# First attention of a gated Flamingo block: exponential read from the score banks with a bias column, weight casts at a later place

## The chip, the cores and the metric

One core of a Trainium2 chip runs the whole program. The metric is the device time of one execution in microseconds; a kernel's time is the median of its runs. TensorE (PE) multiplies matrices into PSUM, VectorE (DVE) and ScalarE (ACT) read PSUM and SBUF, GpSimd (POOL) works on SBUF, and SyncE (SP) issues the transfers. Each engine runs its own instructions in order and waits on semaphores for the others.

## The reference, cut to what matters

Two layers of gated cross-attention, each followed by a gated mixture of experts, over 64 batches of 64 tokens with 128 features. The change touches the first attention alone:

```python
# x: context, latents: tokens; 2 heads of 64; mask (b, 64), True = kept
xn = layernorm(x, ln_x_g, ln_x_b);  ln = layernorm(latents, ln_l_g, ln_l_b)
q = ln @ W_q
kv = jnp.concatenate([xn @ W_kv, ln @ W_kv], axis=1)        # 64 context + 64 latent rows
k, v = (kv[..., :INNER], kv[..., INNER:])
qn = rmsnorm(q, q_gamma) * SCALE;  kn = rmsnorm(k, k_gamma)
sim = jnp.einsum('bhid,bhjd->bhij', qn, kn)
sim = jnp.where(full_mask[:, None, None, :], sim, neg)
attn = jax.nn.softmax(sim.astype(jnp.float32), axis=-1)
out = jnp.einsum('bhij,bhjd->bhid', attn, v)
return out @ W_out + b_out
...
x = x + jnp.tanh(g_xattn[0]) * _L0_xattn_ref(ctx_1024, _layernorm(x, axis=-1), ...)
x = x + jnp.tanh(g_ffn[0]) * _L0_ffn_ref(_layernorm(x, axis=-1), ..., Wg, bg, Wu, bu, Wd, bd)
```

The weights Wg and Wu of the first experts (16 experts, 128 x 256 each) are used there as a sum of a rounded part and a rest; both parts are made during the first attention.

## The kernel before

The program has four stages, one after the other. `stage_attention0` is the first. It walks over 8 octets of 8 batches; `walk` calls each engine's `body(o)` for o = -1, 0, ..., 7, and the order of the statements in `body` is the order of that engine's instructions. A body has a core part (the attention of octet o) and a head part (projections, norms and turned keys of octet o + 1), interleaved. The two are joined by semaphores: `need(engine, sem, n)` waits until sem has reached n.

An octet's way through the engines, with the lines of the code. VectorE makes x_hat and ctx_hat, four calls each (L825, L830). TensorE turns them into the bank psX (L1037, L1039) and makes the scores of the octet before in psS: a row of mask biases, then one matmul for each batch (L1051, L1054), in two halves of four batches. ScalarE scales psX into kv_in, lat (which lies in oT) and kv_in (L942, L944, L946). TensorE projects K and V of the first four batches into psK (L1061), q into psX (L1064), and, when ScalarE has copied psK (L965), K and V of the other four (L1069), which ScalarE copies at L979. VectorE takes the negated maximum of each half of the scores (L865), adds it to the scores and writes the shifted scores to `pr`, named probs (L867); ScalarE takes the exponential in place, one call a half (L958, each with 128 x 512 elements); VectorE sums the rows and inverts the sums (L872, L874); GpSimd multiplies (L739). TensorE turns the probabilities (L1077), ScalarE copies them (L984), TensorE multiplies with V into psS (L1084), ScalarE copies the attended values to oT (L1000, L1001), and TensorE projects them (L1093). VectorE adds the result to x one body later (`finish`, L805, L2364 to L2367).

Beside this VectorE squares and sums k and q (L889, L891), ScalarE takes the square root (L989), and VectorE clamps (L894, on the tile rms), inverts (L896) and scales k and q to kn and qn (L898, L902). TensorE turns them (L1099, L1104) and ScalarE writes kT and qT (L1005, L1009). Exponential and square root use different tables of ScalarE, so each octet has two table loads (at L958 and L989).

The weights are made in the same bodies: ScalarE casts two experts of Wg and Wu to the rounded part (L976, semaphore w_hi, between the copy of q and the second copy of psK), and GpSimd subtracts it from the raw weight (L749), behind the multiplication by the inverse sums and the addition of the gated bias to x (L745). In the last octet GpSimd also scales the first normalised rows of the next stage (L754, L756).

Of the kernel before, what the change touches and what calls it, by code (L numbers as in the profile page):

```python
# [14 lines left out]
F32 = mybir.dt.float32  # L15
# [3 lines left out]
ALU = mybir.AluOpType  # L19
ACT = mybir.ActivationFunctionType  # L20
AX = mybir.AxisListType

P = 128
# [19 lines left out]
def need(eng, sem, count):  # L43

    if isinstance(count, int) and count <= 0:
        return
    eng.wait_ge(sem, count)
# [12 lines left out]
def has_core(o):  # L60
    return not (isinstance(o, int) and o < 0)


def has_head(o):
    return not (isinstance(o, int) and o >= OCTETS - 1)
# [11 lines left out]
def over(ap, n, at):  # L77

    ap = ap.unsqueeze(at)
    shape = list(ap.shape)  # L80
    shape[at] = n
    return ap.to_broadcast(shape)
# [524 lines left out]
def stage_attention0(c):  # L607
# [3 lines left out]
    with ExitStack() as ctx:  # L611
# [44 lines left out]

        names = ("wq_loaded cols_loaded mask_loaded ctx_bn ctx_aggr inv_a inv_b inv_done bias_a "
                 "mask_ready gam_ready gbout_ready zeroed ones_ready x_hat ctx_hat tx kv_in kv_proj kv_copied q_proj "
                 "q_copied squared sum_sq root root_max root_inv kn qn kt qt kT_ready qT_ready sim neg_max shifted "
                 "exped row_sum row_inv probs_normed pt probsT av oT_ready out_proj x_biased x_new bn aggr "  # L660
                 "slots_loaded vecs_loaded slot_bn slot_aggr slot_gb slot_hat slot_tx slot_T slot_hi slot_lo "
                 "w_loaded w_hi wd_loaded gates_loaded gates_ready ident_zeroed ident_ready x_bn "
# [44 lines left out]
        @block.gpsimd  # L707
        def _(pool):
            pool.memset(c.ident[:], 0.0).then_inc(s["ident_zeroed"], 1)
            pool.wait_ge(s["ident_zeroed"], 1)  # L710
            pool.affine_select(out=c.ident[:], in_=c.ident[:], compare_op=ALU.not_equal, fill=1.0, base=0,
                               pattern=[[-1, P]], channel_multiplier=1).then_inc(s["ident_ready"], 1)
            pool.memset(ones[:].bitcast(F32), 0.0).then_inc(s["ones_ready"], 1)
            pool.memset(bias[:].bitcast(F32), 0.0).then_inc(s["ones_ready"], 1)
            pool.wait_ge(s["ones_ready"], 2)
            pool.memset(ones[0:1, :].bitcast(F32), 1.0).then_inc(s["ones_ready"], 1)
            for i in range(2):

                pool.memset(qT[i][:], 0.0).then_inc(s["zeroed"], 1)
            pool.wait_ge(s["cols_loaded"], 16 * 9)  # L720
            pool.tensor_scalar(gam[:, 0:1], gam_raw[:], float(DH) ** -0.5, None, ALU.mult).then_inc(s["gam_ready"], 1)
            pool.wait_ge(s["gates_ready"], 1)
            pool.tensor_scalar(gbout[:], bout[:], c.gates[:, 0:1], None, ALU.mult).then_inc(s["gbout_ready"], 1)

            pool.wait_ge(s["mask_loaded"], 16)
            pool.tensor_scalar(bias[0:1, :], mask_raw[:], -MASKED, MASKED, ALU.mult, ALU.add
                               ).then_inc(s["mask_ready"], 1)
            pool.wait_ge(s["vecs_loaded"], 48)
            pool.tensor_scalar(slot_gb[:], slot_cols[:, 0:2], slot_cols[:, 2:3], None, ALU.mult
                               ).then_inc(s["slot_gb"], 1)  # L730
            pool.wait_ge(s["gbout_ready"], 1)

            def body(o, par):
                if has_core(o):

                    for g in range(2):
                        need(pool, s["row_inv"], 2 * o + g + 1)
                        r = half_of(g)
                        pool.tensor_tensor(pr[:, r, :], pr[:, r, :], over(rs[:, r], P, 2), ALU.mult  # L739
                                           ).then_inc(s["probs_normed"], 1)  # L740
                if has_core(o):

                    need(pool, s["x_hat"], o + 1)
                    xo = c.x[:, bass.ds(4 * o, OP), :]
                    pool.tensor_tensor(xo, xo, over(gbout[:], OP, 1), ALU.add).then_inc(s["x_biased"], 1)  # L745
                    for n, (raw, (hi, lo)) in enumerate(((w0.gate_raw, w0.gate), (w0.up_raw, w0.up))):
                        need(pool, s["w_hi"], 2 * o + n + 1)
                        r = bass.ds(2 * o, 2)
                        pool.tensor_tensor(lo[:, r, :], raw[:, r, :], hi[:, r, :].bitcast(F32), ALU.subtract)  # L749

                if o == OCTETS - 1:
                    pool.wait_ge(s["norm_loaded"], 32)
                    pool.wait_ge(s["first_hat"], 1)
                    pool.tensor_tensor(ready.xn[:], xh[:], over(ready.ng[:], OP, 1), ALU.mult).then_inc(s["first_scaled"], 1)  # L754
                    pool.wait_ge(s["first_scaled"], 1)
                    pool.tensor_tensor(ready.xn[:], ready.xn[:], over(ready.nb[:], OP, 1), ALU.add  # L756
                                       ).then_inc(s["first_normed"], 1)

            walk(pool, body)

        @block.vector
        def _(dve):
# [46 lines left out]
            def body(o, par):  # L809
# [48 lines left out]
                    finish(o - 1)  # L858
                if has_core(o):

                    need(dve, s["pt"], o)
                    for g in range(2):
                        r = half_of(g)
                        need(dve, s["sim"], 2 * o + g + 1)
                        dve.tensor_reduce(nmax[:, r], S[:, r, :], AX.X, ALU.max, negate=True).then_inc(s["neg_max"], 1)  # L865
                        need(dve, s["neg_max"], 2 * o + g + 1)
                        dve.tensor_tensor(pr[:, r, :], S[:, r, :], over(nmax[:, r], P, 2), ALU.add  # L867
                                          ).then_inc(s["shifted"], 1)
                    for g in range(2):
                        r = half_of(g)  # L870
                        need(dve, s["exped"], 2 * o + g + 1)
                        dve.tensor_reduce(rs[:, r], pr[:, r, :], AX.X, ALU.add).then_inc(s["row_sum"], 1)  # L872
                        need(dve, s["row_sum"], 2 * o + g + 1)
                        dve.reciprocal(rs[:, r], rs[:, r]).then_inc(s["row_inv"], 1)  # L874
# [46 lines left out]
        def _(act):  # L921
# [13 lines left out]
            def body(o, par):  # L935
# [16 lines left out]
                if has_core(o):  # L952
                    if isinstance(o, int) and o == 0:
                        act.wait_ge(s["slot_lo"], 1)
                    for g in range(2):
                        r = half_of(g)
                        need(act, s["shifted"], 2 * o + g + 1)
                        act.activation(pr[:, r, :], pr[:, r, :], ACT.Exp).then_inc(s["exped"], 1)  # L958
                if has_head(o):

                    need(act, s["kv_proj"], 2 * h + 1)
# [5 lines left out]
                    need(act, s["qn"], h)  # L967
                    need(act, s["squared"], 3 * h)
                    act.copy(q[:], X[:, 0:OP, :]).then_inc(s["q_copied"], 1)
                if has_core(o):  # L970

                    if isinstance(o, int) and o == 0:
                        act.wait_ge(s["w_loaded"], 32)
                    for raw, (hi, lo) in ((w0.gate_raw, w0.gate), (w0.up_raw, w0.up)):
                        r = bass.ds(2 * o, 2)
                        act.copy(hi[:, r, :], raw[:, r, :]).then_inc(s["w_hi"], 1)  # L976
                if has_head(o):
                    need(act, s["kv_proj"], 2 * h + 2)
                    act.copy(kv[1 - par][:, OB // 2:OB, :], K[:]).then_inc(s["kv_copied"], 1)  # L979
# [13 lines left out]
                if has_core(o):  # L993

                    need(act, s["av"], o + 1)
                    need(act, s["out_proj"], o)
                    if o == OCTETS - 1:
                        act.wait_ge(s["first_tx"], 1)
                        act.copy(ready.lnT[0][:], X[:, 0:OP, :].rearrange("p t n -> p (t n)")).then_inc(s["first_hi"], 1)
                    act.copy(oT[0:DH, :, :], S[0:DH, :, 0:SEQ])  # L1000
                    act.copy(oT[DH:P, :, :], S[DH:P, :, SEQ:P]).then_inc(s["oT_ready"], 1)  # L1001
                if has_head(o):
                    need(act, s["kt"], h + 1)
                    need(act, s["sim"], 2 * (h - 1))
                    act.activation(kT[1 - par][:], X[:], ACT.Identity, scale=gam[:, 1:2]).then_inc(s["kT_ready"], 1)  # L1005
                    need(act, s["qt"], h + 1)
                    for hd in range(HEADS):
                        r = slice(hd * DH, (hd + 1) * DH)
                        last = act.activation(  # L1009
                            qT[1 - par][r, :, hd * SEQ:(hd + 1) * SEQ],  # L1010
                            K[r, 0:2, :].rearrange("p a (t n) -> p (a t) n", n=SEQ),
                            ACT.Identity, scale=gam[r, 0:1])
                    last.then_inc(s["qT_ready"], 1)
# [11 lines left out]
        def _(pe):  # L1025
# [3 lines left out]
            def body(o, par):  # L1029
# [47 lines left out]
                        last = pe.transpose(T[:, b, :], pr[:, b, :], c.ident[:])  # L1077
                    last.then_inc(s["pt"], 1)
                if has_core(o):
                    need(pe, s["shifted"], 2 * o + 2)  # L1080
                    for b in range(OB):
                        if b % (OB // 2) == 0:
                            need(pe, s["probsT"], 2 * o + 1 + b // (OB // 2))
# [1332 lines left out]
```

## Time and profile before

| | us |
|---|---|
| median of 3 runs | 1596.72 (1596.07 to 1596.75) |
| the profiled execution | 1593.58 |
| its span in the trace | 1591.9 |
| TensorE, VectorE, ScalarE, GpSimd busy | 1415.7, 1104.6, 957.2, 538.8 |

The span is what the trace covers from the first to the last instruction; the execution's own time is a little longer. Busy times are sums over the whole program and overlap. The first attention runs from the start to about 191 us. A timeline row gives the start, the duration, the engine, the line, the operation with the tile written and the tiles read, and how many instructions in a row it joins; what stands in brackets is how long the engine idled before it and what ended that.

### The profile page before, as it was taken

The numbers are of one execution on the slowest core, as the hardware profiler recorded it, in microseconds if no ns is written. First come the engines' busy times: TensorE is split into PE (matmuls) and PEld (weight loads), VectorE is DVE, ScalarE is ACT, GpSimd is POOL, SyncE is SP. The second block draws the span as 40 slices with busy tenths as digits, with TensorE's granted clock in tenths as the row PEclk, the third lists the DMA queues.
The fourth block names the chain that finished last, engine by engine and source line by source line (L and its number), as shares of the span: only waits on it lengthen the run. The fifth ranks groups of instructions, "written<-read, shape, count | busy, mean of one in ns | idle before, by whom it ended". The sixth has DMA issues, their size and how long they took to land. (4 is left out here: it accounts for less than half of the span.)

```text
span 1591.9 us, 33228 instructions
## 1 busy us (share of the span) xinstructions
PE 1415.7 (89%) x11869; PEld 1176.5 (74%) x11869; DVE 1104.6 (69%) x2588; ACT 957.2 (60%) x1531; POOL 538.8 (34%) x517
## 2 busy tenths in 40 slices
PE   2777579989999999999999999987999999868885
PEld 1666468878888888888888888876777777646774
DVE  7889576666666766766667666554689999945445
ACT  2788466656666666666666666645666656434452
POOL 2333332232232322322323222212224444544554
PEclk9999799999999999999999999999999999988898
DMA  8200100099970000000000000013000000022226
GB/s 229 58 4 1 36 20 1 2 150 178 42 87 2 1 1 1 2 1 2 1 1 1 1 2 1 2 28 94 1 27 11 15 16 15 23 63 59 70 82 184
DMA packets 124850, 60.43 MB, mean 38 GB/s; under 512 B 41817, under 2 KB 120113, under 8 KB 124562
## 3 DMA queue, kind: packets, MB, share of 16 engines
q1 hardware_dynamic: 120146, 48.92, 16.9%
q0 software_dynamic: 4544, 9.38, 1.8%
q8 instruction: 100, 1.64, 0.4%
q14 instruction: 60, 0.49, 0.1%
HBM read 28.84 MB, written 29.44 MB: 37 GB/s over the span
## 5 line engine op out<-in xcount | busy, mean ns | idle before, releaser
L1410 ACT ACTIVATE gelu<-psG,b_cols 128x512 f32<-128x512 f32 x256 | 176.3, 689 | 174.2 <-PE psG L141 153.6
L1510 PE MATMUL psDown<-w_down,hidden 128*64 128x128 f32 x4096 | 252.0, 276 | 0.6 <-DVE expert_out L1295 0.6
L1289 DVE SCALAR_TENSOR_TENSOR hidden<-psU,b_cols,gelu 128x512 f32<-128x512 f32 x256 | 188.8, 746 | 78.0 <-ACT gelu L1410 51.8
L1510 PEld LDWEIGHTS psDown<-w_down,hidden 128*64 128x64 f32 x4096 | 220.9, 137 | 18.4 <-DVE expert_out L1295 9.0
L1295 DVE TENSOR_TENSOR expert_out<-psDown,b_down 128x512 f32<-128x512 f32 x128 | 87.9, 687 | 148.9 <-PE psDown L1510 148.6
L1242 POOL TENSOR_TENSOR combine_sum<-combine_sum,combineT 128x512 f32<-128x512 f32 x48 | 61.5, 1281 | 346.6 <-ACT combineT L1424 346.6
L1271 POOL TENSOR_TENSOR dispatchT<-dispatchT,dispatch_inv 128x512 f32<-128x512 f32 x64 | 67.7, 1059 | 231.8 <-DVE dispatch_inv L1390 231.8
L1766 POOL TENSOR_TENSOR probs<-probs,row_sum 128x512 f32<-128x512 f32 x64 | 66.4, 1037 | 166.0 <-DVE row_sum L1866 165.4
L139 PE MATMUL psU<-slots_hi,w_up_hi 128*128 128x512 f32 x256 | 103.0, 402 | 10.8 <-DVE hidden L1289 10.7
L139 PE MATMUL psG<-slots_hi,w_gate_hi 128*128 128x512 f32 x256 | 103.2, 403 | 1.8 <-ACT max_c_row L1465 0.7
L141 PE MATMUL psU<-slots_hi,w_up_lo 128*128 128x512 f32 x256 | 100.5, 393 | 0.0
L141 PE MATMUL psG<-slots_hi,w_gate_lo 128*128 128x512 f32 x256 | 100.5, 392 | 0.0
L140 PE MATMUL psU<-slots_lo,w_up_hi 128*128 128x512 f32 x256 | 100.4, 392 | 0.0
L2168 POOL DMA_INDIRECT expert_y<-tile_y,tile_to x78 | 75.1, 963 | 74.6 <-issue 33.0
L140 PE MATMUL psG<-slots_lo,w_gate_hi 128*128 128x512 f32 x256 | 100.1, 391 | 0.0
L1912 ACT ACTIVATE probs<-probs 128x512 f32<-128x512 f32 x64 | 40.5, 632 | 78.4 <-DVE probs L1860 77.8
L1231 POOL TENSOR_TENSOR combineT<-logits,max_c_row 128x512 f32<-128x512 f32 x64 | 83.6, 1312 | 1.5 <-ACT max_c_row L1465 1.5
L1372 DVE TENSOR_TENSOR slots_lo<-psM,slots_hi 128x512 fp32r<-128x512 f32 x128 | 81.9, 681 | 0.3 <-ACT slots_hi L1453 0.3
L1467 ACT ACT_TABLE_LOAD x63 | 80.8, 1283 | 1.1
L1441 ACT ACT_TABLE_LOAD x62 | 79.5, 1283 | 1.1
L1557 PEld LDWEIGHTS psM<-dispatch,x_normed 64*128 64x128 f32 x1024 | 62.4, 188 | 24.1 <-issue 24.1
L2200 DVE TENSOR_TENSOR hidden<-psGU,silu 128x256 f32<-128x256 f32 x78 | 33.1, 424 | 66.4 <-PE psHT L2324 33.2
(392 smaller groups left out, 3560.2 us busy)
## 6 DMA issues: line engine op xcount, KB each, us to landing
sorted_x<-empty_rows SPq DMA_DIRECT2D x1, 12736.0 KB, 76.8
tile_rows<-sorted_x SPq DMA_DIRECT2D x78, 65.0 KB
sorted_x<-empty_rows SPq DMA_DIRECT2D x1, 4544.0 KB, 28.8
ctx<-in_ctx SPq DMA_DIRECT2D x8, 512.0 KB, 7.3
expert_ys<-expert_y SPq DMA_DIRECT2D x16, 256.0 KB, 3.7
x<-in_x SPq DMA_DIRECT2D x4, 512.0 KB, 6.5
w_gate_raw<-in_L_ffn_Wg SPq DMA_DIRECT2D x1, 2048.0 KB, 11.6
w_up_raw<-in_L_ffn_Wu SPq DMA_DIRECT2D x1, 2048.0 KB, 17.1
```

Of the source, the lines that this page charges most:

```text
L139: pe.matmul(out, stationary[0], moving[0], start=start, stop=False, **more)
L140: pe.matmul(out, stationary[0], moving[1], start=False, stop=False, **more)
L141: return pe.matmul(out, stationary[1], moving[0], start=False, stop=stop, **more)
L1231: pool.tensor_tensor(ct[ch % 4][:].rearrange("p t n -> p (t n)"), raw[:, ch, :], mb[:], ALU.subtract).then_inc(s["ct_sub"], 1)
L1289: dve.scalar_tensor_tensor(hid[e][:, half, :], U[half][:], bcol[:, 1, 4 * ch + 2 * e + half:][:, 0:1], gel[half][:], ALU.add, ALU.mult).th ...
L1295: dve.tensor_tensor(eo[g][:], DN[:], over(bd[:, ch, :], OP, 1), ALU.add).then_inc(s["eo_ready"], 1)
L1372: dve.tensor_tensor(lo, M[:, b, :].rearrange("p (t e n) -> p e t n", t=OP, e=2), hi.bitcast(F32), ALU.subtract).then_inc(s["sl_lo"], 1)
L1410: act.activation(gel[half][:], G[half][:], ACT.Gelu, bias=bcol[:, 0, 4 * ch + 2 * e + half:][:, 0:1]).then_inc(s["gelu"], 1)
L1441: act.activation(eb[(ch + 1) % 2][:], eb[(ch + 1) % 2][:], ACT.Exp).then_inc(s["eb_exp"], 1)
L1467: act.activation(warm[:], ones[:], ACT.Gelu)
L1510: last = pe.matmul(DN[e * SEQ:(e + 1) * SEQ, j, :], hid[e][:, half, b * SEQ:(b + 1) * SEQ], wd[:, 2 * ch + e, half, :], start=(half == 0 a ...
L2168: pool.indirect_dma_start(R.groups[TILES[n][0]].ys, bass.IndirectOffsetOnAxis(ap=to[q % SPARE][:, j:j + 1], axis=0), y[q % SPARE][:, j, :] ...
```

## The change

VectorE's pass that shifts the scores (L867, with its two waits and the semaphore `shifted`) is left out. ScalarE reads the scores from psS itself and adds the negated maximum as the bias of the exponential. As the bias is one column for each partition and each batch has a column of its own, there is one call for each batch: eight calls of 128 columns in place of two of 512. VectorE now takes both maxima first, then sums. ScalarE's casts move from behind the copy of q to behind the copies of the attended values, and GpSimd's subtractions to the end of its body, in the last octet behind the first normalised rows.

```diff
@@ GpSimd
                     pool.tensor_tensor(xo, xo, over(gbout[:], OP, 1), ALU.add).then_inc(s["x_biased"], 1)
-                    for n, (raw, (hi, lo)) in enumerate(((w0.gate_raw, w0.gate), (w0.up_raw, w0.up))):
-                        need(pool, s["w_hi"], 2 * o + n + 1)
-                        r = bass.ds(2 * o, 2)
-                        pool.tensor_tensor(lo[:, r, :], raw[:, r, :], hi[:, r, :].bitcast(F32), ALU.subtract)
 
                 if o == OCTETS - 1:
...
+                if has_core(o):
+                    for n, (raw, (hi, lo)) in enumerate(((w0.gate_raw, w0.gate), (w0.up_raw, w0.up))):
+                        need(pool, s["w_hi"], 2 * o + n + 1)
+                        r = bass.ds(2 * o, 2)
+                        pool.tensor_tensor(lo[:, r, :], raw[:, r, :], hi[:, r, :].bitcast(F32), ALU.subtract)
@@ VectorE
-                    need(dve, s["pt"], o)
                     for g in range(2):
                         r = half_of(g)
                         need(dve, s["sim"], 2 * o + g + 1)
+                        need(dve, s["exped"], 2 * o)
                         dve.tensor_reduce(nmax[:, r], S[:, r, :], AX.X, ALU.max, negate=True).then_inc(s["neg_max"], 1)
-                        need(dve, s["neg_max"], 2 * o + g + 1)
-                        dve.tensor_tensor(pr[:, r, :], S[:, r, :], over(nmax[:, r], P, 2), ALU.add
-                                          ).then_inc(s["shifted"], 1)
@@ ScalarE
                     for g in range(2):
                         r = half_of(g)
-                        need(act, s["shifted"], 2 * o + g + 1)
-                        act.activation(pr[:, r, :], pr[:, r, :], ACT.Exp).then_inc(s["exped"], 1)
+                        need(act, s["neg_max"], 2 * o + g + 1)
+                        need(act, s["pt"], o)
+                        for b in range(g * OB // 2, (g + 1) * OB // 2):
+                            last = act.activation(pr[:, b, :], S[:, b, :], ACT.Exp, bias=nmax[:, b:b + 1])
+                        last.then_inc(s["exped"], 1)
...
-                    for raw, (hi, lo) in ((w0.gate_raw, w0.gate), (w0.up_raw, w0.up)):
-                        r = bass.ds(2 * o, 2)
-                        act.copy(hi[:, r, :], raw[:, r, :]).then_inc(s["w_hi"], 1)
...
                     act.copy(oT[0:DH, :, :], S[0:DH, :, 0:SEQ])
                     act.copy(oT[DH:P, :, :], S[DH:P, :, SEQ:P]).then_inc(s["oT_ready"], 1)
+                if has_core(o):
...
+                    for raw, (hi, lo) in ((w0.gate_raw, w0.gate), (w0.up_raw, w0.up)):
+                        r = bass.ds(2 * o, 2)
+                        act.copy(hi[:, r, :], raw[:, r, :]).then_inc(s["w_hi"], 1)
@@ TensorE, ahead of the product with V
-                    need(pe, s["shifted"], 2 * o + 2)
+                    need(pe, s["exped"], 2 * o + 2)
```

On ScalarE, an octet of the steady part before, from the table load of the exponential to kT:

```order
L958 ACT_TABLE_LOAD
L958 ACTIVATE probs<-probs 128x512 x2
L965 COPY kv_0<-psK 128x1024
L969 COPY q<-psX 128x512
L976 CAST w_gate_hi<-w_gate_raw 128x512
L976 CAST w_up_hi<-w_up_raw 128x512
L979 COPY kv_0<-psK 128x1024
L984 COPY probsT<-psT 128x512 x2
L989 ACT_TABLE_LOAD
L989 ACTIVATE rms<-sum_sq 128x24
L1000 COPY oT<-psS 64x512
L1001 COPY oT<-psS 64x512
```

and the same octet now, with the new kernel's line numbers:

```order
L958 ACT_TABLE_LOAD
L958 ACTIVATE probs<-psS,neg_max 128x128 x8
L966 COPY kv_0<-psK 128x1024
L970 COPY q<-psX 128x512
L973 COPY kv_0<-psK 128x1024
L978 COPY probsT<-psT 128x512 x2
L983 ACT_TABLE_LOAD
L983 ACTIVATE rms<-sum_sq 128x24
L994 COPY oT<-psS 64x512
L995 COPY oT<-psS 64x512
L1002 CAST w_gate_hi<-w_gate_raw 128x512
L1002 CAST w_up_hi<-w_up_raw 128x512
```

The two exponentials became eight, and the two casts moved from ahead of the second copy of psK to behind both copies of oT. GpSimd's own order within an octet stays as it was but for its line numbers; what moves there is what its subtractions wait for, as here now, with the semaphores:

```order
L739 TENSOR_TENSOR probs<-probs,row_sum 128x512 [waits a_row_inv] x2
L745 TENSOR_TENSOR x<-x,gated_b_out 128x512 [waits a_x_hat]
L758 TENSOR_TENSOR w_gate_lo<-w_gate_raw,w_gate_hi 128x512 [waits a_w_hi]
L758 TENSOR_TENSOR w_up_lo<-w_up_raw,w_up_hi 128x512 [waits a_w_hi]
```

The semaphore w_hi, for which the subtractions wait, is now raised behind the copies of oT.

## Rows read from the trace of the kernel before

**Rows 1.** Table by windows: PE, PEld, DVE, ACT, POOL busy; PEclk; DMA share, GB/s.

```profile
55.00:120.00 65.00, 50.11 (x352) 43.51 (x352) 58.14 (x124) 51.38 (x73) 25.80 (x19) 1.00 0.01 3
169.00:171.10 2.10, 0.07 (x1) 0.00 (x0) 2.07 (x8) 2.07 (x4) 0.00 (x0) 1.00 0.00 0
178.20:184.40 6.20, 5.42 (x24) 5.05 (x24) 0.00 (x0) 1.07 (x2) 6.12 (x5) 0.50 0.00 0
```

**Rows 2.** Timeline, one octet: start us, us, engine, line, operation, count, [idle before].

```profile
102.47 1.28 ACT L958 ACT_TABLE_LOAD   x1
...
103.76 1.15 ACT L958 ACTIVATE probs<-probs 128x512 f32<-128x512 f32 x2
...
104.42 0.69 DVE L872 TENSOR_REDUCE row_sum<-probs 128x4 f32<-128x512 f32 x1 [0.19 <-ACT probs L958]
104.82 0.99 ACT L965 COPY kv<-psK 128x1024 f32<-128x1024 f32 x1
...
107.89 1.01 ACT L979 COPY kv<-psK 128x1024 f32<-128x1024 f32 x1 [0.56 <-PE psK L1069]
...
109.07 1.07 ACT L984 COPY probsT<-psT 128x512 f32<-128x512 f32 x2 [0.16 <-PE psT L1077]
...
111.71 0.80 DVE L894 TENSOR_SCALAR rms<-rms 128x24 f32<-128x24 f32 x1 [0.87 <-ACT rms L989]
...
112.88 1.22 DVE L898 TENSOR_TENSOR kn<-kv,rms 128x1024 f32<-128x1024 f32 x1
...
114.62 1.11 DVE L825 TENSOR_SCALAR x_hat<-x,x_stats,x_inv 128x128 f32<-128x128 f32 x4
...
115.65 1.11 DVE L830 TENSOR_SCALAR ctx_hat<-ctx,ctx_stats,ctx_inv 128x128 f32<-128x128 f32 x4
...
116.86 0.63 PE L1037 MATMUL psX<-ident,ctx_hat 128*128 128x128 f32 x4 [1.17 <-DVE ctx_hat L830]
...
117.96 0.78 ACT L942 ACTIVATE kv_in<-psX,norm_cols 128x512 f32<-128x512 f32 x1 [0.29 <-PE psX L1039]
...
120.10 1.28 ACT L958 ACT_TABLE_LOAD   x1
```

**Rows 3.** Timeline of the same octet: instructions beside those.

```profile
103.54 0.69 DVE L867 TENSOR_TENSOR probs<-psS,neg_max 128x512 f32<-128x512 f32 x1
...
106.19 0.63 ACT L976 CAST w_gate_hi<-w_gate_raw 128x512 fp32r<-128x512 f32 x1
...
111.21 1.27 POOL L749 TENSOR_TENSOR w_up_lo<-w_up_raw,w_up_hi 128x512 fp32r<-128x512 f32 x1
...
112.45 0.58 ACT L1001 COPY oT<-psS 64x512 f32<-64x512 f32 x1
...
115.29 1.11 ACT L1005 ACTIVATE kT<-psX,qk_gamma 128x1024 f32<-128x1024 f32 x1 [2.26 <-PE psX L1099]
```

**Rows 4.** ScalarE groups by form (busy us, mean ns); timeline, next stage and first octet.

```profile
L1410 ACT ACTIVATE gelu<-psG,b_cols 128x512 f32<-128x512 f32 x256 | 176.3, 689 | 174.2 <-PE psG L141 153.6 <-DVE hidden L1289 16.7
...
L1924 ACT COPY yT<-psY 128x512 f32<-128x512 f32 x64 | 37.6, 587 | 8.0 <-PE psY L2033 7.9
...
L2270 ACT COPY hiddenT<-psHT 128x256 f32<-128x256 f32 x78 | 29.0, 372 | 38.6 <-PE psHT L2324 29.3 <-remote 4.7 <-issue 3.8
...
217.08 1.27 ACT L1410 ACTIVATE gelu<-psG,b_cols 128x512 f32<-128x512 f32 x2
...
38.77 0.18 DVE L894 TENSOR_SCALAR rms<-rms 128x24 f32<-128x24 f32 x1 [0.29 <-ACT rms L989]
```

**Rows 5.** Timeline of the next stage's start: VectorE and GpSimd together.

```profile
215.37 1.05 POOL L1271 TENSOR_TENSOR dispatchT<-dispatchT,dispatch_inv 128x512 f32<-128x512 f32 x1 [6.50 <-DVE dispatch_inv L1390]
215.42 3.83 DVE L1337 TENSOR_SCALAR x_hat<-x,x_stats,x_inv 128x128 f32<-128x128 f32 x4
...
216.37 2.54 POOL L1231 TENSOR_TENSOR combineT<-logits,max_c_row 128x512 f32<-128x512 f32 x2
```

**Rows 6.** Timeline of the last octet: TensorE after its longest wait.

```profile
178.22 1.97 PE L1077 MATMUL psT<-ident,probs 128*128 128x128 f32 x8 [4.82 <-POOL probs L739]
```

More of the change, by code:

```diff
@@ L658, in stage_attention0 @@
                  "mask_ready gam_ready gbout_ready zeroed ones_ready x_hat ctx_hat tx kv_in kv_proj kv_copied q_proj "
-                 "q_copied squared sum_sq root root_max root_inv kn qn kt qt kT_ready qT_ready sim neg_max shifted "
+                 "q_copied squared sum_sq root root_max root_inv kn qn kt qt kT_ready qT_ready sim neg_max "
                  "exped row_sum row_inv probs_normed pt probsT av oT_ready out_proj x_biased x_new bn aggr "
@@ L969, in body @@
                     act.copy(q[:], X[:, 0:OP, :]).then_inc(s["q_copied"], 1)
-                if has_core(o):
-                    if isinstance(o, int) and o == 0:
-                        act.wait_ge(s["w_loaded"], 32)
-                    for raw, (hi, lo) in ((w0.gate_raw, w0.gate), (w0.up_raw, w0.up)):
-                        r = bass.ds(2 * o, 2)
-                        act.copy(hi[:, r, :], raw[:, r, :]).then_inc(s["w_hi"], 1)
                 if has_head(o):
@@ L1001, in body @@
                     act.copy(oT[DH:P, :, :], S[DH:P, :, SEQ:P]).then_inc(s["oT_ready"], 1)
+                if has_core(o):
+                    if isinstance(o, int) and o == 0:
+                        act.wait_ge(s["w_loaded"], 32)
+                    for raw, (hi, lo) in ((w0.gate_raw, w0.gate), (w0.up_raw, w0.up)):
+                        r = bass.ds(2 * o, 2)
+                        act.copy(hi[:, r, :], raw[:, r, :]).then_inc(s["w_hi"], 1)
                 if has_head(o):
```

## The prediction

> **What bounds the kernel now.** The diff touches the first attention alone, so I read the page for the whole (TensorE is the busiest engine over the span) and then only this stage. The table by windows shows its steady part: of 65 us VectorE works 58.1, TensorE 50.1, ScalarE 51.4, at a granted clock of 1.00 [rows 1]. That suggests a stage bound by VectorE, and a change that takes passes from it; but 89% over seven octets says nothing of which wait ends last. The timeline of one octet does. Follow it from one load of the exponential's table to the next, 102.47 to 120.10, which is the period of 17.63 us [rows 2]. Each step there starts where another engine ends: the load ends and the exponentials start (103.76); VectorE's row sum waits 0.19 for them; ScalarE's K/V copy follows at 104.82; that copy frees the bank psK for TensorE's second projection (by the code), and ScalarE's next copy, at 107.89, waits 0.56 for the projection; the copy of the turned probabilities starts at 109.07, the square root releases VectorE at 111.71, and kn, qn, x_hat and ctx_hat run without a gap; TensorE's turns wait 1.17 for ctx_hat, ScalarE's kv_in waits 0.29 for the turns, and behind three such calls comes the next load. So the stage is a ring through all engines with hardly any play, and VectorE's part of it is the stretch from 111.71 to 116.76. The maximum and the shift are not in it: they run beside the kv_in calls and the table load.
>
> **The shift goes.** Two passes of 0.69 us an octet leave VectorE [rows 3]. They run beside the kv_in calls and the table load; the last ends at 104.23, and the row sum behind it starts at 104.42, when the exponential lets it [rows 2, 3]. Worth: nothing in octets 0 to 6. In the last octet no kv_in and no load stand in front of the exponential, so there one pass of 0.69 may come off, against longer exponentials: taken as nothing, plus or minus 0.5 us.
>
> **Eight calls instead of two.** ScalarE's calls with a bias column that read a score bank are seen in the next stage: two of 512 columns take 1.27 us, one takes 0.69, so the second starts 0.58 behind the first. Copies of 512 and 256 columns out of PSUM take 587 and 372 ns, which is 0.84 ns a column [rows 4]. With 384 columns fewer the step is 0.58 - 0.32 = 0.26 us (estimate; no 128-column call with a bias is in the trace). Eight make 2.1 us, where the K/V copy stood 1.06 behind the first exponential: +1.06 on ScalarE. That copy frees TensorE's projection, that one the second copy, which ended at 108.90, 0.17 before the probabilities' copy [rows 2]. So 0.89 us an octet stays on the ring, in seven octets (0 to 6): **+6.2 us**. Bounds: a step of 0.23 gives 0.65 an octet, one of 0.30 gives 1.2, so 4.5 to 8.5 us. The Trainium skill, "ScalarE: Activation LUTs", section "What ACT_TABLE_LOAD costs", puts a call with a bias column at about 280 ns plus 0.833 ns an element, with an overlap of some 93 ns: 0.29 us a step by estimate, and the sum would be 1.6 us higher; no run here shows a call of that width yet.
>
> **The casts move on ScalarE.** They stood at 106.19, in a wait for TensorE (of which 0.56 was left) [rows 2, 3]. Behind the second copy of the attended values, which ends at 113.03, ScalarE idles 2.26 us until kT [rows 3]; two casts with a step of 0.5 fit there. Cost on ScalarE: nothing, covered by the wait for the turned keys; the old place gains nothing either, since TensorE's projection bounds what follows.
>
> **But GpSimd's subtractions move with them, and this is the larger term.** Before, they ran at 109.5 to 112.5, and the second one (111.21, 1.27 us) made VectorE's little maximum on rms last 0.80 instead of 0.18 us [rows 2, 3, 4]. That 0.62 is on the ring and is now gained: kn would start at 112.26. Counted from the probabilities' copy (109.07 = 0): kn at 3.19, its 1.22 ending at 4.41, then qn, x_hat at 4.93, ctx_hat ending at 7.07 instead of 7.69. The gate's cast ends at 3.96 + 0.63 = 4.59, so GpSimd asks while qn runs, and gets its turn before x_hat. What then happens stands in the next stage: four x_hat calls that meet three GpSimd instructions take 3.83 us instead of 1.11 (four at 115.65 take that), one call let through between two of GpSimd's [rows 2, 5]. That is 0.9 us for each GpSimd instruction of 1.05; a subtraction here lasts 1.27 [rows 3], so the pair costs 1.8 (by count) to 2.5 (by length); I take 2.4, since these are the longer ones. ctx_hat then ends at 9.47, 1.78 later than before, and both waits behind it (TensorE's 1.17, ScalarE's 0.29) were for this very chain, so nothing absorbs it. GpSimd's wait for the casts itself holds nobody up: behind the subtractions its queue has the next octet's multiplication by the inverse sums, which comes only after the next exponentials; ScalarE's exponentials now wait for both maxima, which end ahead of the table load or within it. The casts of octets 0 to 5 meet a full x_hat and ctx_hat: 6 x 1.78 = **+10.7 us**, bounds 7.1 to 11.3. Those of octet 6 meet four calls that are not on its path. Those of octet 7 come last: the subtractions end about 3 us behind the attended values, beside the finishing adds; nothing, up to +0.5.
>
> **TensorE's clock.** Its wait before the turns grows from 1.17 to about 2.95 us. A stretch of 2.1 us nearly without matmuls left the granted clock at 1.00; where TensorE had waited 4.82 us (in front of L1077 at 178.22) it was 0.50 afterwards, which is 1.2 in place of 2.4 GHz, and eight turns took 1.97 us [rows 1, 6] instead of some 1.1 (eight from 116.86 to kv_in's start at 117.96 [rows 2]). The new wait lies between. Bounds: never, 0; in six octets, with part of the scores and the projection slowed as well, some 1.8 each, 11 us. I take three of six at 0.9: **+2.7 us**.
>
> **Sum.** 6.2 + 10.7 + 2.7 = 19.6 us on the profiled execution's 1593.58 (span 1591.9): 1613.2. The median of the runs, 1596.72, lies 3.1 above that execution, so 1616.
>
> **Rivals.** (a) *The pair isn't shared in turns: VectorE's calls follow each other so closely that GpSimd gets in only behind ctx_hat.* Then the second half gains (0.62, of which the 0.29 before kv_in is free, since the path over kT stays): 6.2 - 7 x 0.29 = +4.2 us, 1601. For it: x_hat would be queued when qn ends. Against: the rows of the next stage, where four queued calls were parted three times [rows 5]. The Trainium skill, "SBUF — State Buffer", section "Who interferes with whom", says that whichever of the two engines issues first holds the shared pair for the whole instruction; by that rule alone either order is possible here. (b) *Faster: VectorE is the bound after all*, and 2 x 0.69 us an octet come off, eight times: 11 us, 1586. It decides if the row sum's wait of 0.19 is play and not the ring; for it speaks VectorE's 89%, against it that the exponentials start the moment the load ends and that the projection waits for ScalarE's copy [rows 2]. (c) *The clock falls to half in nearly every octet*: 6.2 + 10.7 + 6 x 1.5 = +26 us, 1623, and 1624 at 1.8. (d) *The casts don't matter and the calls are cheap* (step 0.2, and (a) as well): 8 x 0.2 = 1.6, less 1.06 and 0.17 leaves 0.37 an octet, 2.6 in seven, less the 2.0 of (a): +0.6 us, 1597.
>
> **How the numbers follow.** The forecast, with none to four octets at the lower clock, gets 0.65; (c) 0.18; (a) 0.08; (d) 0.04; (b) 0.05. Low end of the forecast: 4.5 + 7.1 without any clock loss, 1608; a little is left for (a), so 1606. High end: 8.5 + 11.3 + 11 would be 1627, which asks for all upper bounds at once: 1626. A measurement of this kernel can tell about 0.2% (3.2 us) from no change. Faster 0.05 (b), within it 0.04 (d), slower 0.91.
>
> **What would show it.** In the profile after: the period between two table loads 20 to 21 us; eight exponentials whose starts lie 0.26 apart; the K/V copy about 2.1 behind the first; GpSimd's two subtractions among x_hat calls that take over 1 us each, while the maximum on rms takes 0.2; TensorE's wait for ctx_hat near 3 us and the clock behind it. The prediction is wrong if x_hat and ctx_hat still take 1.11 each (rival a), if the row sum no longer waits for the exponential and the period falls (b), or if the turns run at half clock in each octet (c).

## The result, and the profile after

The changed kernel takes 1610.31 us (median of 8 runs, 1608.7 to 1611.45), the kernel before beside it 1595.77 (8 runs, 1591.08 to 1596.75): a ratio of 1.0096, with an interval of 1.0085 to 1.0107, or +14.5 us. The forecast was +19.6. The sign and the places were right; each of the three terms of the sum was too large.

The first lines of the page of the changed kernel:

```profile
span 1607.8 us, 33281 instructions
...
PE 1416.8 (88%) x11869; PEld 1181.4 (73%) x11869; DVE 1101.5 (69%) x2572; ACT 964.8 (60%) x1579; POOL 536.8 (33%) x517
```

VectorE is 3.1 us less busy and ScalarE 7.6 us more, and neither of these says +15.9, the difference of the two spans (1591.9 before). The timeline of the octet that answers to [rows 2] says it. Columns as there: start, duration, engine, line, operation, count, and in brackets the idle time before and what ended it.

```profile
108.28 1.28 ACT L958 ACT_TABLE_LOAD   x1
109.57 2.17 ACT L958 ACTIVATE probs<-psS,neg_max 128x128 f32<-128x128 f32 x8
...
110.74 0.69 DVE L870 TENSOR_REDUCE row_sum<-probs 128x4 f32<-128x512 f32 x1 [1.89 <-ACT probs L958]
...
111.58 1.06 ACT L966 COPY kv<-psK 128x1024 f32<-128x1024 f32 x1
...
114.73 1.01 ACT L973 COPY kv<-psK 128x1024 f32<-128x1024 f32 x1 [1.60 <-PE psK L1070]
...
115.64 1.08 ACT L978 COPY probsT<-psT 128x512 f32<-128x512 f32 x2
...
118.35 0.18 DVE L892 TENSOR_SCALAR rms<-rms 128x24 f32<-128x24 f32 x1 [0.29 <-ACT rms L983]
...
120.32 1.54 POOL L758 TENSOR_TENSOR w_gate_lo<-w_gate_raw,w_gate_hi 128x512 fp32r<-128x512 f32 x1 [4.84 <-ACT w_gate_hi L1002]
...
120.65 3.04 DVE L826 TENSOR_SCALAR x_hat<-x,x_stats,x_inv 128x128 f32<-128x128 f32 x4
...
121.82 1.26 POOL L758 TENSOR_TENSOR w_up_lo<-w_up_raw,w_up_hi 128x512 fp32r<-128x512 f32 x1
...
123.61 1.10 DVE L831 TENSOR_SCALAR ctx_hat<-ctx,ctx_stats,ctx_inv 128x128 f32<-128x128 f32 x4
...
124.81 0.63 PE L1038 MATMUL psX<-ident,ctx_hat 128*128 128x128 f32 x4 [2.69 <-DVE ctx_hat L831]
...
125.91 0.78 ACT L940 ACTIVATE kv_in<-psX,norm_cols 128x512 f32<-128x512 f32 x1 [1.81 <-PE psX L1040]
...
128.04 1.28 ACT L958 ACT_TABLE_LOAD   x1
...
146.48 0.78 ACT L940 ACTIVATE kv_in<-psX,norm_cols 128x512 f32<-128x512 f32 x1 [2.62 <-PE psX L1040]
```

Cut the ring in three at ScalarE's instructions. From the first exponential to the copy of the turned probabilities it was 5.31 us (103.76 to 109.07) and is 6.07 (109.57 to 115.64): +0.76, the eight calls. From that copy to kv_in it was 8.89 (109.07 to 117.96) and is 10.27 (115.64 to 125.91; 10.20 in other octets): +1.31 to +1.38, the GpSimd pair among x_hat's calls (+1.93), less what the clamp on rms gains (0.62). From kv_in to the next exponential it was and is 3.43. The period goes from 17.63 to 19.77.

The last row stands in the next octet, and its wait of 2.62 in place of 1.81 has another cause: the turns ahead of it ran at half clock. The table by windows shows four stretches behind TensorE's wait for ctx_hat, one in each of four octets. Columns as in [rows 1]; the granted clock stands third from the end.

```profile
105.00:108.00 3.00, 2.96 (x26) 2.92 (x26) 2.58 (x8) 1.86 (x3) 0.00 (x0) 1.00 0.23 49
125.00:128.00 3.00, 2.90 (x26) 2.70 (x24) 2.41 (x9) 2.09 (x3) 0.00 (x0) 1.00 0.02 5
144.70:147.80 3.10, 3.10 (x16) 3.10 (x16) 1.65 (x7) 1.32 (x2) 0.00 (x0) 0.50 0.00 0
165.10:168.20 3.10, 2.87 (x14) 2.90 (x15) 2.08 (x8) 0.89 (x2) 0.00 (x0) 0.50 0.00 0
```

At 0.50 (1.2 GHz) TensorE issues 14 to 16 matmuls in the time in which it issues 26 at 1.00. Two more such stretches of octets 0 to 5 begin at 66.0 and 86.4.

What a stretch costs goes by where it begins. At 144.5 and 164.9 the granted clock fell with or ahead of the first turn (144.51, 165.33), and the second part of these octets is 11.08 and 11.33, against 10.20 at full clock; 0.25 of the 11.33 is TensorE's wait itself, 2.87 for 2.62. At 66.0 it fell amid the turns, which had begun at 65.34: 10.52. At 86.4 it fell behind them, when the scores had begun (86.16): 10.19. The first part is 6.06 or 6.07 in all of octets 0 to 6. So slow turns are paid here, and slow scores are not.

The bookkeeping goes by the starts of the first exponentials of octets 0 to 7. Before, the seven periods between them are 17.71, 17.62, 17.63, 17.63, 17.63, 18.11, 16.81; after, 20.01, 19.69, 19.70, 19.77, 20.58, 20.82, 17.61. The differences add up to 15.04. Seven times 0.76 is 5.3, six times 1.31 is 7.9, and what is left, 1.8, lies in three of the four octets with half clock (0.2, 0.9 and 0.6; in the last of them the kernel before had a longer second part too, 9.38 in place of 8.89). The last octet's own length adds 0.6 (17.6 to 18.2), and the first exponential of octet 0 starts 0.64 earlier, so the next stage begins at 206.5 in place of 191.6: +15.0.

### The profile page after: what moved, and what is told of

Same layout as the page of the kernel before. It is cut to its first block and busy times, and to the rows that moved or that the text cites. A ratio compares the mean times of both kernels' runs of the same rounds, so it can differ in the third digit from the quotient of the medians.

```text
span 1607.8 us, 33281 instructions
## 1 busy us (share of the span) xinstructions
PE 1416.8 (88%) x11869; PEld 1181.4 (73%) x11869; DVE 1101.5 (69%) x2572; ACT 964.8 (60%) x1579; POOL 536.8 (33%) x517
## 3 DMA queue, kind: packets, MB, share of 16 engines
q0 software_dynamic: 4544, 9.38, 1.8%
## 5 line engine op out<-in xcount | busy, mean ns | idle before, releaser
L1511 PEld LDWEIGHTS psDown<-w_down,hidden 128*64 128x64 f32 x4096 | 220.9, 137 | 18.4 <-DVE expert_out L1296 9.0
L139 PE MATMUL psU<-slots_hi,w_up_hi 128*128 128x512 f32 x256 | 102.9, 402 | 10.8 <-DVE hidden L1290 10.7
```

The source lines that it names most:

```text
L139: pe.matmul(out, stationary[0], moving[0], start=start, stop=False, **more)
L1511: last = pe.matmul(DN[e * SEQ:(e + 1) * SEQ, j, :], hid[e][:, half, b * SEQ:(b + 1) * SEQ], wd[:, 2 * ch + e, half, :], start=(half == 0 a ...
```

## The experiments

Each kernel is told by its period (first exponential to first exponential, octets 0 to 6), by the start of the next stage, and by its ratio to the kernel before on the same chip. The stages behind, which no kernel here edits, last 1400 to 1411 us in these profiles, so a ratio can hold some us that do not come from the edited stage; the period is free of them.

| kernel | steady period | last period | next stage starts | ratio (interval) |
|---|---|---|---|---|
| before | 17.63 | 16.81 | 191.6 | 1 |
| after | 19.69 to 20.82 | 17.61 | 206.5 | 1.0096 (1.0085 to 1.0107) |
| casts_back | 18.20 | 16.64 | 194.7 | 1.0013 (0.9998 to 1.0027) |
| casts_alone | 19.5 to 19.7 | 17.22 | 204.8 | 1.0071 (1.0054 to 1.0087) |
| subs_held | 18.00 | 16.66 | 192.4 | 0.9998 (0.9986 to 1.0011) |
| no_max | 17.59 | 15.25 | 189.3 | 0.9967 (0.9955 to 0.9980) |
| casts_alone_warm | 19.26 | 17.49 | 201.7 | 1.0096 (1.0073 to 1.0119) |
| after_warm | 20.02 | 17.45 | 205.4 | 1.0130 (1.0106 to 1.0154) |
| before_held_kt | 17.30 | 18.84 | 192.0 | 0.9996 (0.9985 to 1.0007) |
| no_max_held_kt | 17.04 | 17.23 | 186.6 | 0.9954 (0.9939 to 0.9969) |

**casts_back**: the changed kernel with ScalarE's casts at their old place, so the exponential's change alone.

```diff
 act.copy(q[:], X[:, 0:OP, :]).then_inc(s["q_copied"], 1)
+if has_core(o):                      # the block of the two casts, w_hi
+    ...
 ...
 act.copy(oT[DH:P, :, :], ...)
-if has_core(o):
-    ...
```

> The changed kernel with ScalarE's casts put back between the copy of q and the second copy of psK; the exponential stays as changed. My theory (two costs: eight calls about 0.76 us an octet, subtractions between VectorE's x_hat calls about 1.3 us an octet): x_hat takes 1.11 us again, the clamp of rms 0.8 us again, period of the steady octets about 18.4 us, kernel about 5 us over the one before, 1601. Rival A (the moved casts are the whole cost): 1596, period 17.6. Rival B (the eight calls are the whole cost): 1610, period near 19.7.

```profile
102.75 1.28 ACT L958 ACT_TABLE_LOAD   x1
...
104.04 2.17 ACT L958 ACTIVATE probs<-psS,neg_max 128x128 f32<-128x128 f32 x8
...
110.10 1.08 ACT L985 COPY probsT<-psT 128x512 f32<-128x512 f32 x2
...
112.93 0.22 ACT L990 ACTIVATE rms<-sum_sq 128x24 f32<-128x24 f32 x1 [0.44 <-DVE sum_sq L889]
...
115.48 1.11 DVE L826 TENSOR_SCALAR x_hat<-x,x_stats,x_inv 128x128 f32<-128x128 f32 x4
...
120.96 1.28 ACT L958 ACT_TABLE_LOAD   x1
```

The timeline of one octet: the exponentials still put the copy of the turned probabilities 6.06 behind the first of them, +0.75, and x_hat is back at 1.11. The period is 18.20, where I had expected 18.4: the octet pays 0.57 of the 0.75 only. GpSimd's subtractions now start later, and the clamp on rms that they held for 0.80 before takes 0.18 here and 0.6 in other octets; some of this goes to the root, which waits 0.44 for VectorE's sum of squares. The exponential's half of the change alone is worth +3.1 us on the stage.

**casts_alone**: the kernel before with the casts, and GpSimd's subtractions with them, at their new place.

```diff
@@ ScalarE
 act.copy(q[:], X[:, 0:OP, :]).then_inc(s["q_copied"], 1)
-if has_core(o):                      # the block of the two casts
-    ...
 act.copy(oT[DH:P, :, :], ...)
+if has_core(o):
+    ...
@@ GpSimd: the two subtractions behind the block of the last octet
```

> The kernel before with the casts and the subtractions alone moved, exponential and shift as they were. My theory: x_hat's four calls take about 3 us, the clamp of rms 0.18, period about 18.9 us where the clock stays whole and up to 0.9 more where it does not; kernel 8 to 10 us over the one before, 1604 to 1606. Rival A (the casts are the whole cost): 1610. Rival B (the calls are the whole cost): 1596.

```profile
108.23 1.28 ACT L959 ACT_TABLE_LOAD   x1
...
110.27 0.69 DVE L868 TENSOR_TENSOR probs<-psS,neg_max 128x512 f32<-128x512 f32 x1
...
111.00 0.63 ACT L959 ACTIVATE probs<-probs 128x512 f32<-128x512 f32 x1 [0.84 <-DVE probs L868]
...
115.52 1.08 ACT L978 COPY probsT<-psT 128x512 f32<-128x512 f32 x2
...
120.46 3.03 DVE L826 TENSOR_SCALAR x_hat<-x,x_stats,x_inv 128x128 f32<-128x128 f32 x4
...
125.73 0.78 ACT L943 ACTIVATE kv_in<-psX,norm_cols 128x512 f32<-128x512 f32 x1 [1.74 <-PE psX L1040]
```

Without any edit of the exponential x_hat takes 3.03 and the period is 19.6: nearly all of the loss. But 0.57 and 2.0 add up to more than the 2.07 of both together. A part of the reason is in the second and third rows: the scores in front of them ran at half clock, as the window shows,

```profile
106.60:109.70 3.10, 3.10 (x15) 3.04 (x15) 1.81 (x5) 3.07 (x5) 0.00 (x0) 0.50 0.20 40
```

so the maximum and the shift of the second half come late, and the second exponential waits 0.84 for them. The period's three parts without half clock would be 5.31 + 10.21 (115.52 to 125.73) + 3.42 = 18.94, against 19.49 to 19.70 measured from octet 0 to octet 5, so half clock costs 0.55 to 0.76 an octet here; it falls in five of octets 0 to 5. Slow turns pay for some of that (the second part is up to 10.79), the late shift for the rest (the first part is up to 5.99). In the changed kernel no shift stands between the scores and the exponential, and an octet with half clock (from 86.4) is 19.69 long, like its neighbour without: there the delay is hidden. Without half clock the casts alone would cost 18.94 - 17.63 = 1.31, which with the 0.76 of the calls is the 2.07 of both.

**subs_held**: the changed kernel, with GpSimd's subtractions held until ctx_hat is done.

```diff
 need(pool, s["w_hi"], 2 * o + n + 1)
+if isinstance(o, int) and o < OCTETS - 2:
+    need(pool, s["ctx_hat"], o + 3)
 pool.tensor_tensor(lo[:, r, :], raw[:, r, :], hi[:, r, :].bitcast(F32), ALU.subtract)
```

> The changed kernel, with GpSimd's two subtractions of octets 0 to 5 made to wait until ctx_hat of the next head is done, so that they cannot fall between VectorE's x_hat calls; casts and exponential as changed. My theory (it is the subtractions, not the casts on ScalarE, that cost): x_hat 1.11 us, clamp of rms 0.18, period 17.63 + 0.76 - 0.29 = 18.1 us, kernel about 1599. Rival (the casts delay ScalarE itself, ahead of kT): x_hat is short again but kT stays late, period 19 or more, kernel 1605 or more.

```profile
114.84 1.11 DVE L828 TENSOR_SCALAR x_hat<-x,x_stats,x_inv 128x128 f32<-128x128 f32 x4
...
115.91 1.11 ACT L1008 ACTIVATE kT<-psX,qk_gamma 128x1024 f32<-128x1024 f32 x1 [0.96 <-PE psX L1102]
...
117.12 1.27 POOL L760 TENSOR_TENSOR w_gate_lo<-w_gate_raw,w_gate_hi 128x512 fp32r<-128x512 f32 x1 [7.45 <-DVE ctx_hat L833]
...
117.17 0.63 PE L1040 MATMUL psX<-ident,ctx_hat 128*128 128x128 f32 x4 [0.86 <-ACT kT L1008]
```

The timeline: ScalarE's casts stay where the change put them, only the subtractions wait, and x_hat is 1.11 again. This separates the two halves of the move: the casts on ScalarE cost nothing, the subtractions that follow them cost everything. TensorE's turns now wait 0.86 for kT and no longer for ctx_hat, so the path over the turned keys is the next bound: 18.00 = 17.63 + 0.77 for the calls - 0.40 of the second part. The kernel is no slower than before (0.9998), where I had expected some 3 us; the stage says +0.9.

**no_max**: the kernel before without maximum and shift; the exponential reads the scores with no bias, in two calls of 512. (The softmax is the same in real numbers without the subtraction of the maximum; normalised q and k bound the scores.)

```diff
@@ VectorE
-    dve.tensor_reduce(nmax[:, r], S[:, r, :], AX.X, ALU.max, negate=True)
-    dve.tensor_tensor(pr[:, r, :], S[:, r, :], over(nmax[:, r], P, 2), ALU.add)
@@ ScalarE
-    act.activation(pr[:, r, :], pr[:, r, :], ACT.Exp)
+    act.activation(pr[:, r, :], S[:, r, :], ACT.Exp)
```

> The kernel before without maximum and shift: two exponentials of 128x512 an octet read the score banks with no bias (the scores are bounded by the two norms, so the softmax is the same in real numbers). Casts in the old place. VectorE loses four passes of 0.69 us an octet. My theory (the ring through ScalarE's table load bounds octets 0 to 6): period stays at 17.6 us, VectorE only waits longer for the exponential; a gain only in the first and the last octet, where the exponential waited for the shift: 0.6 + 2.7 us, kernel about 1592.5. Rival (VectorE bounds the stage): 2.75 us an octet, 22 us, kernel about 1574.

```profile
102.42 1.09 ACT L951 ACTIVATE probs<-psS 128x512 f32<-128x512 f32 x2
...
103.05 0.69 DVE L864 TENSOR_REDUCE row_sum<-probs 128x4 f32<-128x512 f32 x1 [3.28 <-ACT probs L951]
```

This is the strongest form of rival (b): not two but four passes, 2.75 us an octet, leave VectorE. The period falls from 17.63 to 17.59. All that VectorE gains turns into the wait of 3.28 in front of the row sum. A gain shows in the last period alone (15.25 for 16.81), where no kv_in stands in front of the exponential and it had waited 1.60 for the shift. VectorE, busy for 89% of the stage, is not its bound.

**casts_alone_warm and after_warm**: casts_alone and the changed kernel, each with 14 needless f32 matmuls of TensorE into a bank that is free at that time, in its wait for ctx_hat (the trace counts each as two passes).

```diff
 # behind the turns of qn
+if has_core(o):
+    for n in range(14):
+        pe.matmul(S[:, n % OB, :], c.ident[:], c.ident[:], start=True, stop=True)
```

> The kernel with the casts alone moved, plus 14 idle matmuls of the identity by itself into psS behind the turned q of each octet from 0 on, so that TensorE works in the gap before the turns; their result is overwritten by the scores. My theory (the moved subtractions cost 1.3 us an octet by themselves, and the clock that falls in the longer gap the rest of the 2.0 us seen): granted clock 1.00 through octets 0 to 6, x_hat still about 3 us, period 18.9 to 19.0 instead of 19.6. Rival (the clock has no part; the whole 2.0 us is the pair): period stays at 19.6.

> The changed kernel with the same 14 idle matmuls. My theory (behind the eight calls there is room for slow scores, since nothing waits for a shift any more): period 19.7 as in the octets of full clock, the two octets of 20.6 and 20.8 come down to about 19.7 and 20.1; kernel 1.5 to 3 us under the changed one. Rival (the clock costs there as much as with the casts alone): period 19.0 or less, kernel 4 to 5 us under it.

The timelines of casts_alone_warm and then of after_warm:

```profile
139.07 3.29 PE L1109 MATMUL psS<-ident 128*128 128x128 f32 x28
...
142.20 0.60 PE L1038 MATMUL psX<-ident,ctx_hat 128*128 128x128 f32 x4
...
146.71 1.15 ACT L959 ACTIVATE probs<-probs 128x512 f32<-128x512 f32 x2
```

```profile
122.25 3.29 PE L1109 MATMUL psS<-ident 128*128 128x128 f32 x28
...
123.90 1.11 DVE L831 TENSOR_SCALAR ctx_hat<-ctx,ctx_stats,ctx_inv 128x128 f32<-128x128 f32 x4
...
125.37 0.60 PE L1038 MATMUL psX<-ident,ctx_hat 128*128 128x128 f32 x4
```

With TensorE kept at work no octet from 0 to 6 falls to half clock, and the periods are even: 19.26 and 20.02. The passes have a price of their own. In after_warm they last until about 125.5 (122.25 + 3.29; the ends of matmuls are modelled), ctx_hat ends at 125.01, and the turns that started 0.10 behind ctx_hat now start 0.36 behind it; kv_in ends up 0.32 later. I had not reckoned with that price: I had expected 18.9 to 19.0 and 19.7. 18.94 + 0.32 = 19.26, and 19.70 + 0.32 = 20.02. So both periods come out of the parts above, the 18.94 included, which so far was only worked out. The gain that I expected of after_warm missed: its stage is 1.1 us shorter than that of the changed kernel, and its kernel is not faster. Both warm kernels are slower by 5 to 7 us (ratios 1.0096 and 1.0130) than their stages say; their later stages last 1410 us. Why is open.

**before_held_kt and no_max_held_kt**: the kernel before, and no_max, each with the subtractions held until ctx_hat (as in subs_held) and with TensorE turning kn ahead of the output projection, so that neither the clamp on rms nor kT is late.

```diff
 # GpSimd: as in subs_held
 # TensorE
+    # the turns of kn (psX<-ident,kn), moved up
     need(pe, s["oT_ready"], o + 1)
     for p in range(OP):
         last = pe.matmul(T[:, p, :], oT[:, 2 * p:2 * p + 2, :], w_out[:], ...)
-    # the turns of kn
```

> The kernel before with the subtractions made to wait for ctx_hat of the next head, and TensorE turning kn ahead of the output projection. Casts, shift and exponential as before. My theory (the clamp of rms is on the ring): clamp 0.18 instead of 0.8, kT 0.6 us earlier, period 17.0 to 17.1, kernel 4 us under the one before, 0.997. Rival (the clamp's wait is covered): period 17.6, kernel unchanged.

> The same without maximum and shift, two exponentials of 128x512 an octet straight from the score banks. My theory: period 17.0 as before_held_kt, and the gain of the last octet on top; kernel 6 to 7 us under the one before, 0.996. Rival (VectorE bounds): period 15 or less, kernel 20 us under.

The timeline of before_held_kt:

```profile
110.13 0.18 DVE L896 TENSOR_SCALAR rms<-rms 128x24 f32<-128x24 f32 x1 [0.89 <-ACT rms L991]
...
115.94 1.27 POOL L751 TENSOR_TENSOR w_up_lo<-w_up_raw,w_up_hi 128x512 fp32r<-128x512 f32 x1
...
116.05 1.45 DVE L2369 TENSOR_SCALAR x<-x_fresh 128x512 f32<-128x512 f32 x1
...
120.26 0.63 ACT L960 ACTIVATE probs<-probs 128x512 f32<-128x512 f32 x1 [0.38 <-DVE probs L869]
```

and of no_max_held_kt:

```profile
99.33 1.28 ACT L953 ACT_TABLE_LOAD   x1
...
108.54 0.18 DVE L888 TENSOR_SCALAR rms<-rms 128x24 f32<-128x24 f32 x1 [0.87 <-ACT rms L984]
...
116.37 1.28 ACT L953 ACT_TABLE_LOAD   x1
```

The clamp is down to 0.18 in both. In the first the held subtraction meets VectorE one step further on: the copy to x, 0.41 long otherwise, takes 1.45, so maximum and shift come late and the second exponential waits 0.38. The period is 17.30, but the last period is 18.84 in place of 16.81: in octet 6 the output projection now stands ahead of the turns of qn, and at half clock (0.50 from 166.0 to 169.0) it takes 1.92 in place of 1.16. How much of the 2.03 is the order and how much the clock no run separates. The kernel is where it was (0.9996), which I had not expected. In the second the last period grows as well (17.23, for 15.25 of no_max), but no shift is there to be late, the period is 17.04 (two table loads 17.04 apart) and the kernel is 0.9954 of the one before, faster than both kernels of this case. Holding the subtractions helps where nothing on the ring stands behind the place that they are moved to.

## Why the prediction was right, and where it was too large

The measured 1610.31 lies in the range of 1606 to 1626, in its lower part. The causes of the three terms are in the traces; their sizes were all too large, the second by most.

- **What bounds the stage**: right. A ring with hardly any play; VectorE's passes for the maximum are off it (no_max: 2.75 us an octet less work, period -0.04). Rival (b) falls.
- **The shift goes: nothing in octets 0 to 6**: right. The last octet was put at nothing, plus or minus 0.5: its own length grew by 0.6, and octet 0 began 0.64 earlier.
- **Eight calls**: forecast a step of 0.26 and 0.89 an octet, measured 0.76; 5.3 us in place of 6.2. The K/V copy starts 2.01 behind the first of eight (2.1 forecast; 1.06 before). The Trainium skill, "ScalarE: Activation LUTs", section "What ACT_TABLE_LOAD costs", gave a step of 0.29 by estimate; the trace has 2.01 / 8 = 0.25. So the call was mis-sized by a little: +0.95 on the K/V copy for +1.06 forecast (by its own numbers 2.1 - 1.06 = 1.04). The play that takes some of it was as forecast, 0.19 (0.95 - 0.76) for 0.17: the copy of the turned probabilities now starts directly behind the second K/V copy and no longer waits for TensorE's turns.
- **The casts on ScalarE: nothing**: right, and shown by subs_held.
- **The GpSimd pair among x_hat's calls**: the right mechanism (x_hat 1.11 to 3.04), the wrong size. I took 2.4 by the length of the subtractions, measured is 1.93; the lower bound, 1.8 by their count, was the better one. The single calls of x_hat show why the full length was too much: the first two ran 120.65 to 121.94 and 121.87 to 123.17, each ending 0.08 behind a subtraction (121.86, 123.09), the other two took 0.33 each. The starts of the first three are 1.22 and 1.23 apart in place of 0.26, so a subtraction costs its length less the step of the call that it holds. The gain on rms came as forecast (0.80 to 0.18). The second part of the ring grew by 1.31 to 1.38 in place of 1.78, in six octets 7.9 us in place of 10.7. This is the largest miss of the sum. VectorE's queued calls and GpSimd's were let in by turns, which refutes rival (a). The Trainium skill, "SBUF — State Buffer", section "Who interferes with whom", says that of GpSimd and a VectorE in a two-port mode the one that issues first gets the shared pair of ports for the whole instruction, and the other blocks; the trace agrees, as the two held calls end right behind the subtractions.
- **The clock**: forecast three of six octets at 0.9 (2.7 us); measured four of six at half clock, at a total of 1.8 us. The 0.9 holds for the two octets whose turns ran slow from the start (11.08 and, without the longer wait, 11.08, for 10.20); one of the others lost 0.2 and one nothing, as the clock fell amid or behind the turns. That it fell there and not elsewhere the prediction had no means to tell. Rival (c) would have needed nearly every octet to pay: casts_alone shows what that looks like, 0.55 to 0.76 an octet.
- **The sum**: 5.3 + 7.9 + 1.8 = 15.0 against the 15.04 of the periods. The predicted period of 20 to 21 us was 19.7 to 20.8, and TensorE's wait of near 3 was 2.6 to 2.9. The 3.1 us that I added for the distance of the profiled execution from the median did not move the difference, but it set the level: the runs beside the changed kernel had a median of 1595.77, 0.95 below the 1596.72 that I started from.

Terms of the sum don't add up in general: the calls alone cost 0.57 an octet, the casts alone 2.0, both 2.07, because the clamp on rms gives 0.18 back to the calls alone, and half clock costs the casts alone 0.55 to 0.76, while the 2.07 is that of octets which lose nothing by it.

## What to carry to other kernels

Moving a step on one engine moves its partner on another, and the partner's neighbours decide what it costs: here two free casts on ScalarE brought two GpSimd subtractions among four VectorE calls on the ring. A pass that is removed is worth what the next wait leaves of it; look for who waits for it before counting its length, however busy its engine is. When a wait must be placed somewhere, follow what it meets at the new place too: held behind ctx_hat, the subtractions gained 0.62 on the clamp and lost part of it on the next copy.

## What the runs showed of the hardware that I had not expected

- A GpSimd instruction costs the VectorE calls that it meets less than its own length: two of 1.26 to 1.54 us added 1.93 us to four x_hat calls, some 0.96 each. A short VectorE instruction can pay more than its own length: the copy to x takes 0.41 alone and 1.45 behind a subtraction.
- The same wait of TensorE left the clock at 1.00 in one octet and at 0.50 in another: in the changed kernel 2.61 us before the turns at 105.04 (1.00 behind it) and 2.62 before those at 144.51 (0.50). The length of the wait alone does not tell which octet pays.

```profile
105.04 0.63 PE L1038 MATMUL psX<-ident,ctx_hat 128*128 128x128 f32 x4 [2.61 <-DVE ctx_hat L831]
...
144.51 1.08 PE L1038 MATMUL psX<-ident,ctx_hat 128*128 128x128 f32 x4 [2.62 <-DVE ctx_hat L831]
```

- Slow matmuls are not a loss in themselves: of the changed kernel's four octets with half clock the one whose turns were done when the clock fell lost nothing, the others 0.2 to 0.9, while the period of casts_alone paid 0.55 to 0.76 throughout. There slow scores cost too, as the second exponential waits for a shift that waits for them.
